# A four-layer graph kernel: setup joined to the adjacency stage, layer one normed by pairs, projection with two rows a partition, attention over one ring of adjacency blocks

## The diff under test

Setup is no stage of its own: x and layer one's weight are loaded first in the adjacency stage, which projects x before it turns the adjacency, and has four tiles for loads and three for stores where it had two and two.

```diff
-        setup_phase(nc, keep, x, b0, b2, att_src, att_dst, o_rows)
-        adjacency_phase(nc, keep, adj, adj_t)
-        gcn_phase(nc, keep, adj_t, w0, keep.deg0, keep.bias0, True)
-        projection_phase(nc, keep, (wq, wk, wv), (q_parts, k_parts), (q_norms, k_norms), v_ext)
+                adjacency_phase(nc, keep, x, w0, b0, b2, att_src, att_dst, adj, adj_t, o_rows, first, proj)
+                first_phase(nc, keep, adj_t, factors, (wq, wk, wv), first, proj)
+            projection_phase(nc, keep, proj, (q_parts, k_parts), (q_norms, k_norms), v_ext)
...
...
+            pe.wait_ge(x_loaded, 2 * LOAD)
+            for i in range(BLOCKS):
+                ins = nc.tensor.transpose(ps[:, P * i:P * (i + 1)], keep.x[:, i, :], keep.ident[:, :])
...
+            for i in range(BLOCKS):
+                ins = nc.tensor.matmul(ps[:, P * i:P * (i + 1)], x_t[:, P * i:P * (i + 1)], w_t, start=True, stop=True)
+            ins.then_inc(projected, 1)
+            pe.wait_ge(padded, NAT_BUFS)
+            pe.wait_ge(biased, 1)
+            for i in range(BLOCKS):
...
...
+            sp.wait_ge(stored[0], LOAD)
+            layer.load(sp, adj_t, 0)
...
```

```diff
+                if b:
+                    dve.wait_ge(done, i + 1)
+                    norm.moments_of(nc, link, x, t)
+                    norm.scale(nc, dve, link, x, t)
...
+                for n in range(2):
+                    of = POOL_BLOCKS[per * n]
+                    nc.scalar.activation(factor[b][:, per * n:per * (n + 1), :],
+                                         layer.tile[b][:, of:of + 3 * per - 2:3, :], ACT.Exp, scale=2.0).then_inc(made, 1)
...
+                if i % 2:
+                    if t >= 1:
+                        copy_x(t - 1)
+                    norm.root(nc, act, t)
```

```diff
-        parts = [mem.sb(f"qk_parts{b}", [P, SPLITS, HEADS, P]) for b in range(PART_BUFS)]
+        parts = [mem.sb(f"qk_parts{b}", [P, SPLITS, HEADS, 2, P]) for b in range(PART_BUFS)]
...
-                    ins = nc.tensor.matmul(slot(u)[:, c:c + BANK], x_t[:, P * i:P * (i + 1)],
+                        ins = nc.tensor.matmul(slot(n)[:, c:c + BANK], proj.x_two[:, u // 2, odd, :],
...
-                nc.scalar.activation(part(b, 0), slot(u), ACT.Copy
+                    nc.scalar.activation(part(b, 0, odd), by_head(slot(n)), ACT.Copy).then_inc(rounded, 1)
```

```diff
-CHUNK_GROUPS = ((0, 2, 7), (14, 2, 6))
+CHUNKS = ((14, 6), (20, 6), (0, 7), (7, 7))
+GROUPS_OF_CHUNKS = ((6, 2), (7, 2))
+ADJ_SLOTS = BLOCKS + 6
...
+class AdjRing:
+    EARLY = (0, 1)
+    def slot(self, c, j):
+        return (BLOCKS * c + j) % ADJ_SLOTS
+    def load(self, sp, c, part, factored):
+        first, nb = CHUNKS[c]
+        for j in range(*ADJ_PARTS[part]):
+            of = self.adj_t[first:first + nb, :, j, :]
+            if factored and j in POOL_BLOCKS:
+                of = self.factors[first:first + nb, :, POOL_BLOCKS.index(j), :]
+            sp.dma_start(self.block(c, j, nb * P).rearrange("p (i q) -> p i q", q=P), of.rearrange("i p q -> p i q")
+                         ).then_inc(self.loaded[part], LOAD)
...
+            for part in ring.EARLY:
+                ring.load(sp, 0, part, True)
...
+                if more:
+                    sp.wait_ge(ring.loaded[0], ring.ready(c, 0, n_pool > 0))
+                    if c:
+                        used(c - 1, BLOCKS)
+                    ring.load(sp, c + 1, 0, n_pool > 0)
...
+                    used(c, ADJ_PARTS[1][1] - spare)
+                    ring.load(sp, c + 1, 1, n_pool > 0)
...
+                    all_scored(done)
+                    load(c + 1, 1, 1)
+                    used(c, ADJ_PARTS[3][1] - spare)
+                    ring.load(sp, c + 1, 3, n_pool > 0)
...
-                        if factors and b == 0:
-                            act.wait_ge(adj_loaded[part_of[j]], (c + 1) * (nb * LOAD))
-                            nc.scalar.activation(adj_c[:, j, :], adj_c[:, j, :], ACT.Exp, scale=2.0
-                                                 ).then_inc(factored, 1)
```

More of the change, by code:

```diff
@@ L40 @@
 LOAD = 16
-PART_BUFS = 4
+PART_BUFS = 3
+NAT_BUFS = 4
+TURN_BUFS = 3
 EDGE_LOADS = 3
@@ L184, in setup_phase, with __init__, adjacency_phase @@
+class Projection:
+    def __init__(self, mem):
+        self.x_t = mem.sb("qkv_x_t", [P, NP])
+        self.x_two = mem.sb("qkv_x_two", [P, BLOCKS // 2, 2, P])
+        self.w_t = mem.sb("wqkv_t", [P, 3 * HEADS * P])
+def adjacency_phase(nc, keep, x_in, w0, b0, b2, att_src, att_dst, adj, adj_t, o_rows, layer, proj):
+    regular = adj[0:FULL].rearrange("(i p) m -> i p m", p=P)
+    flat_t = adj_t.rearrange("i p j q -> i p (j q)")
     with ExitStack() as stack:
         mem = Memory(nc, stack)
+        nat = [mem.sb(f"nat{b}", [P, NP]) for b in range(NAT_BUFS)]
+        tr = [mem.sb(f"tr{b}", [P, NP]) for b in range(TURN_BUFS)]
+        x_t, w_t = proj.x_t, proj.w_t[:, 0:F]
@@ new lines, in _ @@
+            v = nc.vector
+            link = Chain(dve, chain)
+            v.memset(keep.x[96:P, BLOCKS - 1, :], 0.0).then_inc(zeroed, 1)
+            v.memset(tail[:, :], 1.0).then_inc(zeroed, 1)
+            v.memset(keep.ones[:, :], 1.0)
+            for b in range(NAT_BUFS):
+                v.memset(nat[b][:, N:NP], 0.0).then_inc(padded, 1)
+            dve.wait_ge(x_turned, 1)
+            v.tensor_copy(x_t[:, half:NP], ps[:, half:NP]).then_inc(x_copied, 1)
+            dve.wait_ge(x_turned, 2)
@@ new lines, in _ @@
+            v.tensor_copy(w_t, w_bank).then_inc(x_copied, 1)
+            dve.wait_ge(projected, 1)
+            dve.wait_ge(bias_loaded, LOAD)
+            v.tensor_tensor(layer.z[:, :, :], ps[:, 0:NP].rearrange("p (i f) -> p i f", f=F),
+                            keep.bias0[:, :].unsqueeze(1).to_broadcast([P, BLOCKS, F]), ALU.add).then_inc(biased, 1)
+            dve.wait_ge(padded, NAT_BUFS)
+            for i in range(BLOCKS):
+                b = i % NAT_BUFS
+                dve.wait_ge(loaded[b], loads_of(i))
+                v.reduce_sum(keep.rowsum[:, i:i + 1], nat[b][:, 0:N], AX.X)
+                v.tensor_reduce(keep.absmax[:, i:i + 1], nat[b][:, 0:N], axis=AX.X, op=ALU.max,
+                                apply_absolute_value=True).then_inc(summed, 1)
+                if i == BLOCKS - NAT_BUFS:
+                    dve.wait_ge(turned[1], BLOCKS - NAT_BUFS)
+                    dve.wait_ge(summed, BLOCKS - NAT_BUFS)
+                    v.memset(nat[last][96:P, :], 0.0).then_inc(last_zeroed, 1)
@@ L332, in _, with first_phase @@
             inverse_root(nc, link, keep.deg0[:, :], tmp[:, :], floor[:, :])
-            link(nc.vector.tensor_tensor(keep.deg0[:, :], keep.deg0[:, :], positive[:, :], ALU.mult))
-def gcn_phase(nc, keep, adj_t, weight, deg, bias, inner):
-    flat_t = adj_t.rearrange("i p j q -> i p (j q)")
-    name = "g0" if inner else "g2"
-    x = keep.x
+            link(v.tensor_tensor(keep.deg0[:, :], keep.deg0[:, :], positive[:, :], ALU.mult))
+def first_phase(nc, keep, adj_t, factors, weights, layer, proj):
+    x, z, deg = keep.x, layer.z, keep.deg0
+    pairs, mid = BLOCKS // 2, BLOCKS // 2
@@ L352, in gcn_phase @@
[L352 to L358 removed]
+        w = mem.sb("wqkv", [P, 3, HEADS, F])
+        tmp = [mem.sb(f"g0tmp{b}", [P, F]) for b in range(2)]
@@ new lines, in first_phase @@
+        factor = [mem.sb(f"g0factor{b}", [P, len(POOL_BLOCKS), P]) for b in range(TILE_BUFS)]
+        norm = RowNorm(mem, "g0", 2)
+        w_loaded, w_turned, w_copied = mem.sem("wqkv_loaded"), mem.sem("wqkv_turned"), mem.sem("wqkv_copied")
+        z_ready, acc_ready, added, done = (mem.sem("g0" + n) for n in ("z_ready", "acc_ready", "added", "done"))
+        x_turned, x_copied = mem.sem("g0xn_turned"), mem.sem("g0xn_copied")
+        made, kept = mem.sem("g0made"), mem.sems("g0kept", TILE_BUFS)
@@ L364, in _, with store @@
-            with sp.Fori(0, BLOCKS // 2) as t:
-                for b in range(2):
-                    sp.wait_ge(acc_ready[b], t)
-                    sp.dma_start(tile[b][:, :, :].rearrange("p j q -> p (j q)"),
-                                 flat_t[2 * t + b]).then_inc(loaded[b], LOAD)
+            def store(k):
+                sp.wait_ge(made, 2 * k + 2)
+                sp.dma_start(factors[k], factor[k % TILE_BUFS][:, :, :]).then_inc(kept[k % TILE_BUFS], LOAD)
+            for n, weight in enumerate(weights):
+                sp.dma_start(w[:, n], weight.rearrange("(c h) f -> c h f", h=HEADS)).then_inc(w_loaded, LOAD)
@@ L370, in _ @@
+            store(0)
+            for i in range(TILE_BUFS, BLOCKS):
+                sp.wait_ge(made, 2 * (i - TILE_BUFS) + 2)
+                sp.wait_ge(acc_ready, i - TILE_BUFS + 1)
+                layer.load(sp, adj_t, i)
+                store(i - 2)
+            store(BLOCKS - 2)
+            store(BLOCKS - 1)
+            for b in range(TILE_BUFS):
+                sp.wait_ge(kept[b], len(range(b, BLOCKS, TILE_BUFS)) * LOAD)
         @block.tensor
         def _(pe):
-            for i in range(BLOCKS):
```

(143 more changed lines are left out.)

686 lines of the change are left out of this document (296 added, 390 removed).

## The computation

```python
def _L0_gnn_ref(x, adj, W, b):
    h = x @ W.T + b
    a = adj + jnp.eye(adj.shape[0], dtype=adj.dtype)
    rowsum = a.sum(axis=1)
    r_inv_sqrt = jnp.where(rowsum > 0, rowsum ** (-0.5), 0.0)
    a_norm = a * r_inv_sqrt[:, None] * r_inv_sqrt[None, :]
    return a_norm @ h

def _L1_gnn_ref(x, spatial_encoding, edge_encoding, Wq, Wk, Wv, Wo):
    ...
    q = (x @ Wq.T).reshape(d, n, h)          # d = 128, n = 3327, h = 8; k and v alike
    a = jnp.einsum('dnh,dmh->dnm', q, k) * scale
    a = a + spatial_encoding + edge_encoding  # both are adj
    a = jax.nn.softmax(a, axis=2)
    out = jnp.einsum('dnm,dmh->dnh', a, v)
    return out.reshape(n, h * d) @ Wo.T

x = _layernorm(x + _L0_gnn_ref(x, adj, L0_gnn_W, L0_gnn_b), axis=-1)
x = _layernorm(x + _L1_gnn_ref(x, adj, adj, L1_gnn_Wq, ...), axis=-1)
x = _layernorm(x + _L2_gnn_ref(x, adj, L2_gnn_W, L2_gnn_b), axis=-1)
x = _layernorm(x + _L3_gnn_ref(x, adj, L3_gnn_weight, ...), axis=-1)
```

## Baseline

| what | value |
|---|---|
| time, median of 3 | 11,377.94 us (11,377.24 to 11,385.38) |
| profiled execution: time, span | 11,372.95 us, 11,371.2 us |
| TensorE, ScalarE, VectorE, GpSimd busy | 10,347.5, 10,362.4, 9,970.1, 8,141.1 us (91%, 91%, 88%, 72%) |
| setup's transfers, first load of the adjacency, end of the adjacency stage | 0.74 us, 16.14 us, 260 us |
| 0 to 244 us | DMA share 0.91, 356 GB/s, VectorE busy 180.5 us |
| layer one's TensorE, its norm, projection's first matmul | 260 to 460, 460 to 481, 496 us |
| bound stage, shift, first exponential of attention | from 778, 807, 844 us |
| 3180 to 3240 us (first change of chunk) | ScalarE busy 55.0 of 60 us |
| 3240 to 3360 us (inside a chunk) | ScalarE busy 120.0 of 120 us |
| factors in the first batch of the first chunk | 8 x 0.83 us on ScalarE |

### Profiler output for the unedited kernel

How to read it: one execution, slowest core, us unless ns; L and a number is a source line. 1 busy time by engine, 2 the same in 40 slices (tenths; PEclk the granted TensorE clock), 3 DMA queues, 4 the chain that set the end, 5 groups by cost and what they waited for, 6 DMA issues and landing times. The chain is left out here.

```text
span 11371.2 us, 371147 instructions
## 1 busy us (share of the span) xinstructions
PE 10347.5 (91%) x138582; PEld 5321.7 (47%) x138582; DVE 9970.1 (88%) x10702; ACT 10362.4 (91%) x8620; POOL 8141.1 (72%) x4114
## 2 busy tenths in 40 slices
PE   5749999999999999999799999999999999999988
PEld 4614555555545555555344444444444444444474
DVE  7348999999989999999799999999899999999958
ACT  3149999999999999999899999999999999999925
POOL 0007888888878888888688888888788888888800
PEclk7979999999999999999899999999999999999999
DMA  8694443433454433433433333333433333333364
GB/s 331 217 254 77 62 62 61 62 61 62 62 94 62 62 61 61 62 61 62 90 54 53 55 55 55 54 54 55 93 54 54 55 55 54 53 55 55 52 197 178
DMA packets 505827, 943.45 MB, mean 83 GB/s; under 512 B 100743, under 2 KB 453390, under 8 KB 454702
## 3 DMA queue, kind: packets, MB, share of 16 engines
q1 hardware_dynamic: 505740, 942.28, 42.4%
HBM read 799.88 MB, written 142.00 MB: 83 GB/s over the span
## 5 line engine op out<-in xcount | busy, mean ns | idle before, releaser
L1101 DVE SCALAR_TENSOR_TENSOR a_probs<-ps,a_adj 128x768 f32<-128x768 f32 (+1 forms) x9216 | 8976.8, 1020 | 776.3 <-PE ps L991 663.4
L1076 POOL TENSOR_TENSOR a_pool_probs<-a_pool_probs,a_adj 128x768 f32<-128x768 f32 (+1 forms) x4096 | 8124.6, 1984 | 1860.7 <-ACT a_pool_probs L1051 1860.7
L1056 ACT ACTIVATE a_probs<-a_probs 128x1536 f32<-128x1536 f32 (+3 forms) x4096 | 8207.4, 2004 | 12.6 <-DVE a_probs L1101 12.2
L991 PE MATMUL ps<-a_q,a_k 34*128 34x384 f32 (+1 forms) x26624 | 4457.4, 406 | 650.6 <-ACT a_pool_probs L1051 367.7
L1051 ACT ACTIVATE a_pool_probs<-ps 128x768 f32<-128x768 f32 (+1 forms) x4096 | 4486.9, 1095 | 32.6 <-PE ps L991 32.5
L1011 PE MATMUL ps<-a_probs,a_v 128*9 128x192 f32 (+1 forms) x73728 | 4012.9, 341 | 0.0
L991 PEld LDWEIGHTS ps<-a_q,a_k 34*128 34x128 f32 x26624 | 2180.5, 185 | 3179.4 <-ACT a_pool_probs L1051 1187.8
L1011 PEld LDWEIGHTS ps<-a_probs,a_v 128*9 128x9 f32 x73728 | 1952.1, 91 | 1273.0 <-issue 126.4
L1011 PE MATMUL ps<-a_pool_probs,a_v 128*9 128x192 f32 (+1 forms) x32768 | 2218.9, 343 | 2.3 <-POOL a_pool_probs L1076 2.2
L1011 PEld LDWEIGHTS ps<-a_pool_probs,a_v 128*9 128x9 f32 x32768 | 489.5, 89 | 986.3 <-issue 980.6
L571 POOL MEMSET v_rows<- 128x512 f32 x2 | 1.9, 1054 | 480.1 <-POOLq L83 480.1
(11 more groups left out here) (177 smaller groups left out, 2104.7 us busy)
## 6 DMA issues: line engine op xcount, KB each, us to landing
a_k<-k_parts SPq DMA_DIRECT2D x2048, 208.0 KB
a_v<-v_ext SPq DMA_DIRECT2D x512, 117.0 KB, 3.4
adj_t<-tr SPq DMA_DIRECT2D x26, 1664.0 KB, 6.4
g0tile<-adj_t SPq DMA_DIRECT2D x26, 1664.0 KB, 6.9
g2tile<-adj_t SPq DMA_DIRECT2D x26, 1664.0 KB, 7.0
nat<-in_adj SPq DMA_DIRECT2D x25, 1663.5 KB, 10.1
e_nat<-in_adj SPq DMA_DIRECT2D x25, 1663.5 KB, 6.8
a_q<-q_parts SPq DMA_DIRECT2D x2048, 12.0 KB
```

Of the source, the lines that this page charges most:

```text
L991: ins = nc.tensor.matmul(ps[:, place + bank:place + bank + half], k_tile[b][row:row + SCORE_ROWS, P * j:P * (j + 1)].bitcast(F32R), q_tile ...
L1056: nc.scalar.activation(sums, sums, ACT.Exp, scale=2.0).then_inc(sums_exped, 1)
L1076: nc.gpsimd.tensor_tensor(flat(k), flat(k), adj_c[:, j, :], ALU.mult).then_inc(multiplied, 1)
L1101: v.scalar_tensor_tensor(out=halves(flat(k)), in0=score(j), scalar=SCALE / 2, in1=halves(adj_c[:, j, :]), op0=ALU.mult, op1=ALU.add).then_ ...
```

## On the chip

The edit saved 1.7% of the run time.

The changed kernel takes 11,191.24 us (median of 4, 11,189.97 to 11,192.98), the one before 11,379.80 us beside it; the ratio is 0.9834, 95% interval 0.9819 to 0.985. The profiled executions have spans of 11,188.5 and 11,371.2 us, 182.7 us apart, and that difference splits by stage as follows. Each boundary is an instruction that both traces have; a layer's last sum is VectorE's last addition to `g0tmp`.

What follows compares the result with a forecast made beforehand. ScalarE was taken to bound the kernel, with gains at the seams: 4 + 20 + 23 + 50 + 22 + 45 + 20 + 12 - 12 + 3 = 187 us, giving 11,190 us, range 11,145 to 11,245 us.

Steps and rivals of the forecast that it cites:

- The main claim: Whole kernel: ScalarE bounds it, about 9,950 of 11,371 us in attention stay, and the gain comes at the seams.
- The adjacency stage: Setup and adjacency, 260 us: held by transfers of 87 MB at 0.91 of the engines' time; earlier loads credited 4 us.
- Layer one's entry: First matmul over the adjacency comes some 6 us after the stage begins, x being projected earlier: 20 us gained.
- Layer one's blocks: Layer one's loop of about 6.5 us a block stays with TensorE; no gain credited.
- Layer one's exit: Norm and turning of x and weights: pairs leave the last pair and a barrier, near 12 us; 23 us gained.
- The projection: Pieces of 1 KB need about 230 of 282 us, then ScalarE, VectorE and TensorE bind together: 50 us gained.
- Attention's start: Attention waits for its adjacency until 844.50 and stutters after; early loads give 22 us.
- The changes of chunk: In attention: 45 us between the calls with the stutter, 20 inside the second call, 12 inside the first, minus 12.
- the new stalls: In attention: ring loads beside the q and k loads may stall it again, minus 12 us.
- The output phase: The output phase, behind attention, saves 3 us.
- The strongest way to the other side: Attention: ring loads, split waits, longer q/k issue make ScalarE wait 0.4 us in each of 512 batches, 205 us; kernel 11,395.

## Review

### Why the prediction held, and which of its terms did not

The kernel was forecast at 11,190 us and took 11,191. The main claim was right: the body of attention, some 9,900 us in which ScalarE works without a break, was not touched, and the gain came at the seams of the stages. Five pieces made 179 of the 182.7 us: layer one with its entry and exit 63.4, attention's chunks 47.2, the projection 30.0, the adjacency stage 25.6, attention's start 12.8. But that the sum came out so near is luck, since its errors cancel: four terms were too small, by 43 us together, and four too large, by 47.

**The adjacency stage: 4 us forecast, 25.6 measured.** The step that failed read a DMA share of 0.91 as a stage held by its transfers, so that only an earlier start could help. That start gave nothing by itself: the first load was issued 6.7 us sooner (9.46 for 16.14 us), but VectorE's first reduction came 6.6 us later (29.59 for 23.03), behind the projection of x. What gained was that the transfers could go faster: the rate rose from 366 to 418 GB/s (0.94 to 1.01 in share) when four tiles for loads and three for stores replaced two and two. With two and two tiles put back in the changed kernel the stage was 44.0 us longer, at 344 GB/s, and the kernel took 11,242.8 us; inside the stage (90 to 210 us) the share was 1.00 there and 1.01 in the changed kernel, at 369 and 427 GB/s. Waits for loads, 101.0 us on TensorE before, could not tell this, since a full DMA would show them too. The Trainium skill, in "DMA: Bandwidth & Descriptors", section "Specifications", gives a fabric ceiling of 435 GB/s and about 358 GB/s for a core, half of what a memory stack gives its two cores; with one core at work this trace goes past the second (418 over 190 us) and stays under the first. What is left to gain here is bounded by VectorE, too, which is busy 177.10 of those 190 us.

**Layer one's entry: 20 us forecast, 19.9 measured.** x is turned and projected while the first adjacency tiles arrive, and nothing of that is left between the stages. No run took this part back by itself; the two traces show it.

**Layer one's blocks: 0 forecast, 14.2 measured.** The forecast said that the loop stays with TensorE, and put nothing for TensorE's waits in it. That was the step that failed: before, TensorE waited 15.4 us there for loads, since with two tiles a load could only start when a block was done. With the third tile these waits are gone, and the factors and turned weights fit beside. With two tiles the changed kernel's blocks took 195 us instead of 159.4, and the kernel 11,228.3 us.

**Layer one's exit: 23 us forecast, 29.3 measured.** Norming and turning by pairs hides this work beside the blocks. The forecast left 12 us for the last pair and a barrier; 6.8 were needed. With the norm put behind the last block 21.0 of the 29.3 us came back, while the blocks gained 3.4, and the kernel took 11,208.6 us.

**The projection: 50 us forecast, 30.0 measured.** The mechanism was right and its size off. With the stores cut again into 512-byte pieces, all else kept, the stage took 284.4 us (252.7 in the changed kernel, 282.6 before) and the kernel 11,224.1 us. The mis-sized term is the stage's mean rate. The forecast took 230 us for some 77.3 MB, 336 GB/s, and expected the engines to become the limit there; the stage had 306 GB/s. Pieces of 1 KB moved at about 340 GB/s only where nothing but q and k was stored, and at that rate throughout the stage would take 227 us. But the first 13 us had 51 GB/s, the 200 us from 440 us on 323 and the last 20 us 271. The transfers stayed the limit, at a share of 0.99 from 412 to 650 us, with no engine busy more than 158.5 of these 238 us. The two rates give an estimate of the price of a piece, if the DMA engines are taken as busy throughout (the share is 1.01 to 1.04 there). With 16 DMA engines, 512 bytes at 281 GB/s are 16 x 512 / 281 = 29 ns for each engine, 1,024 bytes at 340 GB/s are 48 ns: doubling the bytes adds 19 ns, and some 10 ns would belong to the piece. The Trainium skill names 512 bytes as the least size for line rate ("DMA: Bandwidth & Descriptors", section "Specifications"); here it was not enough: stores in pieces of 512 bytes gave 281 and of 1 KB 340 GB/s, and the adjacency's rows of 13 KB, loads and stores together, 418 GB/s.

**Attention's start: 22 us forecast, about 21 measured.** The first exponential comes 12.8 us sooner after the projection. In the next 100 us ScalarE runs 80 instructions in both kernels, but before 8 of them made factors; 8 more of the others are about 8 us of its pace (an estimate; no run took this part back by itself).

**The changes of chunk: 65 us forecast with the new stalls, about 39 measured** (47.2 less the 8 us above). The change between the two calls was forecast at 45. ScalarE's rest there fell from 47.3 to 19.1 us. With attention in two calls again, and the ring and the loaded factors kept, the rest there was 47.6 us, attention took 24.4 us more and the kernel 11,221.7 us, so the barrier, and the load that had to wait behind it, is the main part. The failed step is that the ring would nearly clear the two other changes of chunk: they were forecast to yield 32 us, less 12 for new stalls at all of them. Their rests grew, from 13.5 to 16.4 and from 13.7 to 17.7 us, and only the factors' time was gained. Only six slots are spare beside the 26 of a chunk, so the blocks behind the first six are loaded only as the last batch frees their slots; at the first change VectorE waits 10.49 us for the last part. And factors made ahead are worth less than their 28.8 us of ScalarE: made in attention again they cost 13.4 us in the trace (and 5.6 in the median, within that variant's spread), as the rests that are there anyway hid the others.

**The output phase: 3 us forecast, 3.8 measured** for all that lies behind attention; no run took this part back.

The strongest way to the other side, a small wait in each of the 512 batches, did not occur: ScalarE's waits in attention behind its start sum to 52.8 us, against 74.2 before.

### What to carry to other kernels

A DMA share above 0.9 does not show that a stage moves all it can: look at the rate beside it, and try more tiles, so that loads and stores are issued further ahead, before calling the stage full. Then look at the engines again: here VectorE came close to being the next limit. When one engine is busy through the main body, look for gains where stages meet: work that can be done beside the stage ahead, norms by pairs, a call boundary that can be dropped. A ring pays as far as its spare slots reach; with few of them it moves the loads into the same last batch as before.

### What the runs showed of the hardware

- The cost of a piece: stores in 512-byte pieces moved at 281 to 283 GB/s in two kernels with different stores, in pieces of 1 KB at 340. Rows of 13 KB, loads and stores together, moved at 418, and at 369 with fewer tiles, so there the length of the row is not all.
- In the adjacency stage a DMA share of 0.94 stood beside 366 GB/s and one of 1.01 beside 418, with rows of the same length; with two tiles put back it was 1.00 beside 369 (90 to 210 us), and at the first change of chunk before, 1.22 beside 273, with other transfers (3150 to 3180 us). The share counts the time that packets took, not how fast they went.
- Two tiles cost the changed adjacency stage more than the same two had cost before: 277.2 against 258.9 us for the stage's end. SyncE's waits for VectorE ahead of a load, 176.9 against 8.3 us, point at the order in which loads and stores are issued, but that is not shown.
